# Six fused transformer stages on one core: a regrouped first stage, retention in four-head tiles, a joined shared expert, own PSUM banks in the second cross attention

**Profiler page.** The page is one execution under the profiler, slowest core; times in us unless marked ns, Lnnn a source line. Parts: engine busy times, 40 slices in busy tenths (PEclk is TensorE's granted clock), DMA queues, the critical chain, the costliest instruction groups (busy, mean ns, idle before and its releaser), DMA issues.

```text
span 105.6 us, 2282 instructions; the slowest of 8 cores (103.2 to 105.6 us)
## 1 busy us (share of the span) xinstructions
PE 97.6 (92%) x729; PEld 72.6 (69%) x729; DVE 56.9 (54%) x172; ACT 51.1 (48%) x110; POOL 19.9 (19%) x29
## 2 busy tenths in 40 slices
PE   4969999999999999998999999998999998989990
PEld 1357897787677777748998955985944775664570
DVE  3575352178858574625969752771464496043331
ACT  0504125954694557776775000389810454672080
POOL 0222002820252600269000021000402101302000
PEclk9999999999999999999999999999999999999999
DMA  1999999999999820000000000000000000000000
GB/s 37 128 248 199 254 394 381 328 306 318 317 350 346 323 106 0 0 6 0 0 3 0 6 0 0 0 0 0 0 6 3 0 0 0 6 6 0 0 0 25
DMA packets 2457, 10.81 MB, mean 102 GB/s; under 512 B 276, under 2 KB 1037, under 8 KB 1805
## 3 DMA queue, kind: packets, MB, share of 16 engines
q1 hardware_dynamic: 2013, 9.85, 29.2%
q10 hardware_dynamic: 432, 0.81, 4.1%
HBM read 10.60 MB, written 0.07 MB: 101 GB/s over the span
## 4 chain that ended last, share of the span: by engine, by line
PE 76%; DVE 8%; issue 5%; ACT 4%; DMA 2%; POOLq 1%; DVEq 0%; ACTq 0%
PE psum L328 41%; PE psum L547 5%; PE psum L506 3%; PE psum L492 3%; PE psum L640 3%; PE psum L556 3%; PE psum L346 3%; PE psum L524 3%; DMA x_sb<-x 2%; DVE nmax L897 2%; PE psum L495 2%; PE psum L342 2%; PE psum L707 2%; PE psum L352 1%; PE psum L358 1%
## 5 line engine op out<-in xcount | busy, mean ns | idle before, releaser
L328 PE MATMUL psum<-warm_b 128*128 128x512 bf16 (+1 forms) x71 | 19.4, 408 | 1.7 <-DVE warm_b L794 1.5
L328 PEld LDWEIGHTS psum<-warm_b 128*128 128x128 bf16 x71 | 7.1, 105 | 8.9 <-issue 4.5
L1324 POOL TENSOR_TENSOR rstd<-ag,half_n 128x1 f32<-128x1 f32 x6 | 3.2, 541 | 36.0 <-DVE ag L779 31.8
L1123 ACT ACT_TABLE_LOAD x6 | 7.7, 1283 | 2.6 <-DVE v L808 2.5
L328 PE MATMUL psum<-hT,moe_sb 128*128 128x128 f32 (+1 forms) x68 | 8.4, 278 | 0.0
L1363 POOL TENSOR_TENSOR p_s<-p_c,p_l 128x512 f32<-128x512 f32 x4 | 5.1, 1276 | 16.2 <-ACT p_l L1212 13.9
L328 PEld LDWEIGHTS psum<-hT,moe_sb 128*128 128x128 f32 (+1 forms) x68 | 7.8, 189 | 0.1
L769 DVE TENSOR_TENSOR o_t<-psum,inverse 128x128 f32<-128x128 f32 x12 | 3.0, 287 | 9.0 <-ACT inverse L1224 7.9
L897 DVE TENSOR_REDUCE nmax<-psum 128x4 f32<-128x992 f32 x6 | 7.1, 1186 | 0.5 <-PE psum L475 0.5
L769 DVE TENSOR_TENSOR arena<-psum,rows_sb 128x512 f32<-128x512 f32 (+1 forms) x8 | 4.5, 558 | 4.6 <-PE psum L328 4.5
L328 PEld LDWEIGHTS psum<-hT,xat_sb 128*128 128x128 f32 x48 | 5.5, 192 | 1.2 <-issue 1.2
(11 more groups left out here) (228 smaller groups left out, 203.4 us busy)
## 6 DMA issues: line engine op xcount, KB each, us to landing
ret_sb<-ret SPq DMA_DIRECT2D x1, 2048.0 KB, 27.5
xat_sb<-xat SPq DMA_DIRECT2D x3, 512.0 KB, 10.2
xat_sb<-xat SPq DMA_DIRECT2D x1, 1280.0 KB, 13.6
down_sb<-down SPq DMA_DIRECT2D x1, 1152.0 KB, 22.7
moe_sb<-moe SPq DMA_DIRECT2D x1, 1104.0 KB, 16.2
moe_sb<-moe SPq DMA_DIRECT2D x1, 1024.0 KB, 19.4
rows_sb<-rows SPq DMA_DIRECT2D x1, 632.0 KB, 11.1
xat_sb<-xat ACTq DMA_DIRECT2D x1, 512.0 KB, 7.4
```

Of the source, the lines that this page charges most:

```text
L328: return mm(out, w, m, start=True, stop=True)
L1123: A(warm[:, at:at + 1], ones_f[0:1, 0:1], func)
L1324: P.tensor_tensor(rstd[:, 0:1], ag[:, 1:2], half_n[:], ALU.pow).then_inc(s["ln_rstd"], 1)
```

**Old kernel.**

| what | value |
|---|---|
| time, median of 3 runs | 107.03 us (106.53 to 107.17) |
| profiled execution | 107.12 us, span of its slowest core 105.6 us (cores 103.2 to 105.6) |
| granted TensorE clock, by core | 0.967 to 1.0 |
| TensorE busy | 97.6 us (92%), x729, of it `keep_warm` and other bf16 products on `warm_b` 19.4 us |
| VectorE busy | 56.9 us (54%) |
| ScalarE busy | 51.1 us (48%) |
| GpSimd busy | 19.9 us (19%) |
| chain that ended last | PE 76%, DVE 8%, issue 5%, ACT 4%, DMA 2% |
| DMA | 10.81 MB, all landed in the first 15 of 40 slices |

**Computes.**

```python
# L0_attn: linear attention, 16 heads of 8
kernel = lambda z: jax.nn.elu(z) + 1.0
Q, K, V = kernel(x @ Wq.T + bq), kernel(x @ Wk.T + bk), x @ Wv.T + bv     # each split in heads
Z = 1.0 / (jnp.einsum('bthd,bhd->bth', Q, K.sum(axis=1)) + 1e-06)
out = jnp.einsum('bthd,bhde->bthe', Q, jnp.einsum('bthd,bthe->bhde', K, V)) * Z[..., None]
return out.reshape(b, t, DIM) @ Wo.T + bo

# L0_xattn (16 heads of 64, mask, layer norm behind), L1_xattn (8 heads of 64, half rotation of k_x)
sim = jnp.einsum('bhid,bhjd->bhij', q, k)         # k, v: context rows and the tokens themselves
out = jnp.einsum('bhij,bhjd->bhid', softmax(sim), v)
return out.reshape(b, m, INNER) @ Wo

# L0_ffn: 32 experts, 8 taken, inner width 64, and one shared expert
shared = jnp.dot(silu(jnp.dot(x, Wg_s) + bg_s) * (jnp.dot(x, Wu_s) + bu_s), Wd_s) + bd_s
down = jnp.einsum('eti,eih->eth', gate * up, Wd) + bd[:, None, :]
routed = jnp.einsum('te,eth->th', w_full, down)
return shared + routed

# L1_attn: retention, 8 heads of 128; rope on the first 64 columns of each head
rot = jnp.stack([-x2, x1], axis=-1).reshape(xr.shape)   # x1, x2: even and odd columns
q_or_k = jnp.concatenate([xr * cos + rot * sin, xp], axis=-1)
Q, K, V = jax.nn.silu(Q), jax.nn.silu(K), jax.nn.silu(V)
A = jnp.einsum('bhqc,bhkc->bhqk', Q, K) * D             # D: decay, lower triangle
out = (jnp.swapaxes(A, -2, -1) @ V).sum(axis=1)         # then a group norm, 16 groups

# L1_ffn: ternary linear, gelu, ternary linear
```

**Change tried.** First stage: three clearings and a cast leave the place between the statistics and the first normalisation (two to GpSimd, the cast ahead of the input's wait); the block mask gets a DMA of its own on ScalarE's queue; the reciprocal of the denominators becomes Ln and Exp on ScalarE; the bias of the output projection, the mask's column, and two of four context key products are issued at other places; the transpose of the next normalisation no longer waits ahead for all of it. Cross attentions: the last unit's two parts are added by VectorE into `p_t`, so that its row sums take one product for each half; in the second, unit 1 and the accumulations use other banks, and the residual is laid before the stage. Experts: the gate and up products of the shared expert are one, its down product and that of the experts' biases are one, and eight warming products become three. Retention: q and k are laid out as even columns, then odd ones, so the swapped projections go; scores of a head are a kept product of 64 rows and two rotated products of 32 rows, summed in a bank for each head; the order is by four heads.

```diff
 MOE, NMOE = columns(("wr", E), ("wg_s", EI), ("wu_s", EI), ("wg", E * EI), ("wu", E * EI))
-DOWN, NDOWN = columns(("bd", D), ("wd_s", D), ("wd", EPAIRS * D))
+DOWN, NDOWN = columns(("rest", D), ("wd", EPAIRS * D))
...
 XAT1, NXAT1 = columns(("k", 512), ("ks", 512), ("v", 512), ("q", 512), ("o", 512))
-RET, NRET = columns(("q_swap", 512), ("q_rot", 512), ("q_kept", 512), ("k_swap", 512), ("k_rot", 512), ("k_kept", 512),
-                    ("v", 1024))
+RET, NRET = columns(("q_rot", 512), ("k_rot", 512), ("q_kept", 512), ("k_kept", 512), ("v", 1024))
...
         t_cos, t_sin, t_rot = ([cut(2 * n + i) for i in range(2)] for n in range(3))
-        r_even, r_odd = ([cut(2 * n + i).rearrange("p (h t) -> p h t", h=4) for i in range(2)] for n in (3, 4))
-        r_heads = (r_even, r_odd)
-        SCORES = (2, 3, 5, 6)
+        r_rot, r_kept = ([cut(2 * n + i).rearrange("p (h t) -> p h t", h=4) for i in range(2)] for n in (3, 4))
+        SCORES = (2, 3, 4, 5, 6, 7, 0, 1)
...
+        def scores_bank(a, u):
+            return 0 if a == 1 and u == 1 else 2 + 2 * (u % 2)
...
         def sums_in(a, u):
-            return bank(1 if u == UNITS[a] - 1 else 7, 2 * S)
+            last = u == UNITS[a] - 1
+            return bank(((7, 1), (4, 5))[a][last], 2 * S)
...
-            b = 0 if u == UNITS[a] - 1 and i else 6
+            last = u == UNITS[a] - 1
+            b = ((6, 0), (2, 3))[a][i] if last else 6
...
                 load(mrow8[at:at + 1, :], mask_d, "mask_in")
-            piece(lin, lin_d, LIN, "block", "experts", "block_in")
+            piece(lin, lin_d, LIN, "wo", "experts", "block_in")
...
             tr(bank(4, S2), cn[:], ident[0:S2, 0:S2]).then_inc(s["cx_turned"], 1)
-            keep_warm(BANK + 2 * S, 6)
+            keep_warm(2 * BANK + 2 * S, 6)
...
             lay(bank(0, D), x[:])
-            lay_bias(bank(0, D), "bo", start=False)
-            pe.wait_ge(s["mask_row"], 2)
-            one(bank(5, 1, slice(0, S2)), mrow[0:1, :], ones_b[0:1, 0:1]).then_inc(s["mask_col"], 1)
+            keep_warm(BANK, 6)
...
-            def context_keys(g):
-                for i in range(4):
+            pe.wait_ge(s["mask_row"], 2)
+            one(bank(3, 1, slice(0, S2)), mrow[0:1, :], ones_b[0:1, 0:1]).then_inc(s["mask_col"], 1)
+            lay_bias(bank(0, D), "bo", start=False)
+            def context_keys(g, some=range(4)):
+                for i in some:
...
                     last = one(bank(5 + g)[:, i * S2:(i + 1) * S2], part(xat0, XAT0, "k", (4 * g + i) * 128, 128), c0T[:])
-                last.then_inc(s["cx_k0"], 1)
+                    if i == 3:
+                        last.then_inc(s["cx_k0"], 1)
...
             pe.wait_ge(s["cx_gain"], 1)
-            pe.wait_ge(s["mask_ok"], 1)
...
             pe.wait_ge(s["k0_in"], 16)
-            context_keys(0)
+            context_keys(0, (0, 1))
...
             pe.wait_ge(s["block_in"], 16)
-            pe.wait_ge(s["la_o"], 2)
+            pe.wait_ge(s["la_o"], 1)
...
             add_to(bank(0, D), o_T[:], part(lin, LIN, "wo")).then_inc(s["la_out"], 1)
+            context_keys(0, (2, 3))
...
             context_values(0, 7)
+            pe.wait_ge(s["mask_ok"], 1)
...
                     if a == 1 and u == 1:
-                        pe.wait_ge(s["at_max"], n + 1)
+                        pe.wait_ge(s["at_max"], n)
...
                         pe.wait_ge(s["at_added"], added_no(a, u) + 1)
-                        parts = ((p_s, S),)
+                        p = p_s
...
                     else:
-                        pe.wait_ge(s["at_probs"], n + 1)
-                        parts = ((p_c[u % 2], S2), (p_l[u % 2], S))
-                    for i, (p, rows_) in enumerate(parts):
-                        for h, half in enumerate(halves):
-                            last = mm(sums_in(a, u)[half, :], ones_f[0:rows_, 0:HD],
-                                      p[0:rows_, 2 * h * S:2 * (h + 1) * S], start=(i == 0), stop=(i == len(parts) - 1),
-                                      skip_group_check=True)
+                        pe.wait_ge(s["at_joined"], a + 1)
+                        p = p_t
+                    for h, half in enumerate(halves):
+                        last = one(sums_in(a, u)[half, :], ones_f[:, 0:HD], p[:, 2 * h * S:2 * (h + 1) * S])
...
                             pe.wait_ge(s["cx_v1_out"], 1)
-                    if n:
+                    if n and not (a == 1 and u == 1):
...
                         pe.wait_ge(s["at_normed"], pair_no(a, p) + 1)
-                        last = mm(bank(2, D), o_t[:, p, :], part(w, table, "o", p * D, D), start=(a == 0 and p == 0),
+                        last = mm(projected_in(a), o_t[:, p, :], part(w, table, "o", p * D, D), start=(a == 0 and p == 0),
...
                         sums(u - 1)
-                if a == 1:
-                    lay(bank(2, D), res[3][:])
-                else:
+                if a == 0:
...
             lay_bias(bank(6, E), "br")
-            keep_warm(4 * BANK, 7)
...
             pe.wait_ge(s["ln_var"], EXPERTS + 1)
-            keep_warm(4 * BANK, 7)
+            keep_warm(3 * BANK, 7)
...
                 else:
-                    last = one(bank(b + j % 2, S, slice(0, EI)), part(moe, MOE, name + "_s"), hT[:])
+                    last = one(bank(b + j % 2, S), part(moe, MOE, "wg_s", 0, 2 * EI), hT[:])
...
             pe.wait_ge(s["mo_w"], 1)
-            one(bank(0, S, slice(0, 3 * E)), w_3[:], ident_b[:]).then_inc(s["mo_wt"], 1)
+            one(bank(0, S, slice(0, 3 * E)), w_3[:], ident_b[:])
+            tr(bank(0, 2 * S, slice(0, E))[:, S:], w_all[:], ident).then_inc(s["mo_wt"], 1)
...
             hidden("wg", QUADS)
-            hidden("wu", QUADS)
...
             pe.wait_ge(s["mo_h"], 4 * QUADS + 1)
-            mm(bank(7, D), hid_s[:], part(down, DOWN, "wd_s")[0:EI, :], start=False, stop=False, skip_group_check=True)
-            mm(bank(7, D), w_f[:], part(down, DOWN, "bd")[0:3 * E, :], start=False, stop=False, skip_group_check=True)
+            mm(bank(7, D), tail[:], part(down, DOWN, "rest"), start=False, stop=False, skip_group_check=True)
...
             h_ready(RETENTION)
-            for kind, first in (("q", 1), ("k", 4)):
-                for b, name in enumerate(("swap", "rot", "kept")):
-                    for p in range(4):
-                        last = one(bank(first + b)[:, p * S:(p + 1) * S], part(ret, RET, f"{kind}_{name}", p * 128, 128),
-                                   hT[:])
-                    last.then_inc(s["re_" + kind], 1)
+            for b, name in ((1, "q_rot"), (6, "k_rot"), (2, "q_kept"), (3, "k_kept")):
+                for p in range(4):
+                    last = one(bank(b)[:, p * S:(p + 1) * S], part(ret, RET, name, p * 128, 128), hT[:])
+                last.then_inc(s["re_" + name], 1)
...
             one(bank(7), hT[:], part(ret, RET, "v", 0, BANK)).then_inc(s["re_v"], 1)
-            pe.wait_ge(s["re_qrot"], 1)
+            pe.wait_ge(s["re_qrot"], 2)
...
-            for i, b in enumerate(SCORES):
-                if i < 2:
-                    pe.wait_ge(s["re_qs"], 3 + i)
-                    pe.wait_ge(s["re_ks"], 3 + i)
-                for p in range(2):
-                    h = 2 * (i // 2) + p
-                    last = one(bank(b)[:, p * S:(p + 1) * S], r_heads[i % 2][0][:, h, :], r_heads[i % 2][1][:, h, :])
+            def head_scores(h, tile, rows_, i, first):
+                return mm(bank(SCORES[h], S), tile[0][rows_, i, :], tile[1][rows_, i, :], start=first,
+                          stop=False, skip_group_check=True)
+            def four_scores(g):
+                for h in range(4 * g, 4 * g + 4):
+                    head_scores(h, r_kept, halves[h % 2], h // 2, True)
+                pe.wait_ge(s["re_qrs"], 1)
+                pe.wait_ge(s["re_krs"], 1)
+                for odd in range(2):
+                    for i in range(4):
+                        last = mm(bank(SCORES[4 * g + i], S), r_rot[0][32 * i:32 * i + 32, 2 * odd + g, :],
+                                  r_rot[1][32 * i:32 * i + 32, 2 * odd + g, :], start=False, stop=(odd == 1),
+                                  skip_group_check=True)
...
+            pe.wait_ge(s["re_qks"], 1)
+            pe.wait_ge(s["re_kks"], 1)
+            four_scores(0)
...
             pe.wait_ge(s["re_vs"], 2)
-            for i in range(len(SCORES)):
-                pe.wait_ge(s["re_ad"], i + 1)
-                for p in range(2):
-                    h = 2 * (2 * (i // 2) + p) + i % 2
-                    last = mm(bank(0, D), r_a[:, (2 * i + p) * S:(2 * i + p + 1) * S], r_v[:, h * D:(h + 1) * D],
-                              start=(i == 0 and p == 0), stop=(i == len(SCORES) - 1 and p == 1))
+            four_scores(1)
+            for h in range(RH):
+                pe.wait_ge(s["re_ad"], 1 + (h >= 4) + (h >= 6))
+                last = mm(bank(2, D), r_a[:, h * S:(h + 1) * S], r_v[:, h * D:(h + 1) * D], start=(h == 0),
```

(124 more changed lines are left out.)

29 lines of the change are left out of this document (17 added, 12 removed).

**After the run.** New time over old: 0.9397, so faster.

| what | before | changed |
|---|---|---|
| time, median | 107.05 us (106.53 to 107.17, 4 runs) | 100.50 us (100.26 to 100.75, 4 runs) |
| ratio | | 0.9397, 95% interval 0.9358 to 0.9436 |
| profiled execution | 107.12 us, cores 103.2 to 105.6 | 100.26 us, cores 97.5 to 98.7 |

The change saves 6.55 us. In some runs of every kernel the cores of one die run a few per cent slower; the times are medians of all runs, the ratios compare undisturbed runs only. The head of the page of the changed kernel: span, TensorE's busy time, and the chain that ended last, by engine.

The account below looks back on a forecast made before the run. The prediction took in-order TensorE, with 76% of the chain of waits, as the bound. Savings of 2.2, 1.8, 0.8, 0.3, 0.5 and 1.1 sum to 6.7 us; with about 0.5 kept back: 100.8 us, between 99.5 and 102.9.

Parts of the forecast that it names:

- 0.5 of it held back: Whole kernel: about 0.5 us of the 6.7 us sum kept back against new waits.
- six places: First stage, retention, warming before the experts, experts, first and second cross attention: 6.7 us saved in sum.
- First stage, forecast 2.2: First stage: earlier first normalisation, output projection near 13.1 instead of 14.8, next transpose 15.7 instead of 18.06; 2.2 us saved.
- The other 1.5: First stage beyond the clearings' 0.7: denominators on ScalarE, output projection ahead of half the context keys.
- Retention, forecast 1.8: Retention: eight of 24 two-pass projections go, group norm starts at 74.9 instead of 76.7; 1.8 us saved.
- The rival that 32-row products don't overlap at all: Retention: 16 products cost 0.22 each, no gain; with new waits and lower clock about 107.3 us; no separate chance given.
- Experts, forecast 0.3: Experts, taken as TensorE-bound: two products less and one transpose more; 0.3 us saved.
- Warming ahead of the experts, forecast 0.8: Before the experts' transpose: five warming products less; its input was ready at 46.1, it ran at 47.0; 0.8 us saved.
- the first cross attention's last sums, forecast 0.5: End of the first cross attention: last sums halved from 1.04, part lost to the bank wait; 0.5 us saved.
- Second cross attention, forecast 1.1: Second cross attention: one maximum fewer to wait for, residual off the tail, last values freed from first normalisation; 1.1 us saved.
- What was feared and didn't come: Earlier stages run into the loads of values and queries; GpSimd holds up VectorE (32-column subtraction 1.16 at 49.25); toward about 107.3 us.

**Why the prediction was right in its sum and wrong in its parts.**

The kernel before took 107.05 us; the changed one was forecast at 100.8 and took 100.50. The sum of the forecast's savings was 6.7 us (0.5 of it held back), the traces show 6.60 on the slowest core. Four of the terms were mis-sized, two each way, and the largest had the wrong cause. That the sum came out so close is in part luck.

- **The main cause.** TensorE's queue was shortened at six places. Five of the savings are the same on every core, 0.72 and 0.98 us about the experts, 1.39 in retention, 0.42 and 0.67 in the two cross attentions; together 4.18 us. With the whole first stage put back as it was, the kernel still took 4.2 us less than the kernel before beside it (104.53 against 108.73). The other 2.42 us are the first stage, and most of them are time that the slowest core no longer spends at the lower clock level. The experts' 0.98 came back when their joined products alone were undone, and 0.98 of retention's 1.39 came when only the swapped projections were left out of the kernel before; 0.72, 0.42 and 0.67 are read from the two traces and weren't tried one by one.
- **First stage, forecast 2.2, measured 2.42: the cause was wrong.** 0.7 was forecast for the clearings taken out of the way of the first normalisation, and 0.66 is what came and what returned when they were put back. The other 1.5 was forecast from the new order of TensorE's products and from the reciprocal on ScalarE. Measured 1.76 on the slowest core, but mostly not from that: with order, reciprocal and the mask's DMA put back, the stretch between the first two transposes is 9.18 us on a core at 2.4 GHz throughout, against 8.97 with the change, and 10.46 to 10.75 against 10.12 or 10.18 on cores whose clock rose between 9.8 and 11 us. So they are worth 0.2 to 0.6 us at a like clock. The step that failed is the price of the products moved out of the way: it was read from the slowest core as if that were their cost, eight fp32 passes in 1.83 us, while on another core of the same execution they took 0.97. The forecast times came true (output projection near 13.1, measured 12.91; transpose at 15.7, measured 15.40), but for another reason: the slowest core before ran at 1.2 GHz until nearly 17 us, the slowest changed one only until between 10 and 11. Over all traces, 16 of 24 cores were at 1.2 GHz in the output projection with the old order and warming, and none of 32 with the new. With only the warming added to the kernel before, two cores of eight stayed low and the time didn't move (108.94 against 108.73); with only the added warming taken out of the changed kernel, 7 of 16 cores were low and the longest stretch was 12.88 us.
- **What is shown of the clock and what isn't.** Shown: the level by core, and that with order and warming together no output projection was at the lower level, in four executions. They don't bring the higher level to all cores from the start: five of the eight cores of the changed kernel were at 1.2 GHz until 10 to 11 us, and their stretch is 1.15 us longer for it (10.12 against 8.97). The Trainium skill, page TensorE: Matmul & The Clock Gate, section What's actually happening, says that the engine falls to 1.2 GHz when idle and rises to 2.4 when it has been busy of late. The trace agrees in direction: on one core without the added warming the engine ran at the higher level from 5.5 to 11 us, with waits of 0.71 and 0.75 us ahead of its products at 8.79 and 10.21, and did those from 11.3 us on at the lower level. Which wait is decisive isn't shown, nor which of the reordered parts matters, and an idle time of 0.93 us ahead of the first transpose alone did no harm.
- **Retention, forecast 1.8, measured 1.39.** The mechanism held: leaving out only the eight swapped projections from the kernel before shortened the stretch from 11.90 to 10.92, which is 0.98 of the 1.39. The term mis-sized is what TensorE does after the scores of the first four heads. Counted from the first projection, the forecast had VectorE done after 5.5 us, ScalarE after 6.2 and those scores after 7.0; measured 5.45, 6.17 and 7.05. From there to the last product it had 2.9 us (71.8 to 74.7) and the trace shows 3.3 (67.04 to 70.31): 0.65 and 0.66 for the 64-row and the 32-row products of the other four heads, and 1.98 for the values. The rival that 32-row products don't overlap at all (0.22 each, no gain) was far off: eight of them, two passes each, take 0.73.
- **Experts, forecast 0.3, measured 0.98.** The forecast counted two products less and one transpose more, at the price of full ones. The weight loads show that a product of another shape among full ones also costs 0.1 to 0.2 us at most of its changes: with the two joins undone, four passes more made the stretch 0.98 us longer on every core (14.23 against 13.25), not the 0.3 of the count. The Trainium skill, page TensorEngine Tiling (Array Packing), section Key Properties, states that changing the tiling mode drains the engine; the rows agree for three changes, with gaps of 0.11 to 0.18 us around such products, and show none at a fourth, from 96-row products to a full one. That the gaps are that drain is an inference.
- **Warming ahead of the experts, forecast 0.8, measured 0.72; the first cross attention's last sums, forecast 0.5, measured 0.42.** Both as reckoned: three warming products ended at 43.0, and the transpose at 43.16 waited for VectorE's `xn`, no longer for them.
- **Second cross attention, forecast 1.1, measured 0.67.** The forecast's path was the last values, which no longer wait for the first normalisation, and they did come 1.06 us sooner (10.43 us behind `hT` instead of 11.49). But they no longer ended last: the last normalisation waited for the inverse of the row sums and came only 0.39 us sooner (11.90 behind `hT` instead of 12.29). That chain stayed serial: the sums waited 0.52 us for the addition that the change put on VectorE and ended at 86.40, Ln started at 86.56, Exp at 87.08, the normalisation at 87.67. The other 0.27 is the shorter tail, as only the last pair's projection is left behind the normalisation.
- **What was feared and didn't come.** In the first comparison no product waited for the loads of values or queries; in a second comparison the context values waited 0.36 us for theirs on one core. VectorE's 32-column subtraction was held up less (0.54 instead of 1.16 us), and made no difference to the length of the stage: with the joins undone and the subtraction still at 0.54, the stage is as long as before (14.23).

**What to carry to other kernels.**

Before a product's time is taken from a trace, compare the same row on another core or later in the span: passes of 0.23 us beside others of 0.11 are a clock level, not a cost, and a granted clock of 1.00 doesn't rule that level out on a core that hasn't risen yet. On eight cores, the time is that of the slowest, so what shortens only the worst core's stretch pays, and what leaves two cores late doesn't; judge it by the longest stretch over many cores, and judge the rest by stretches between fixed events, which here mostly repeat within 0.05 us at an equal granted clock while whole runs moved by 2. Joining small products of odd shapes into a full one saves the changes of shape as well as the passes.

**What else the runs showed of the hardware.**

- The same kernel took 0.9397 of the kernel before in one comparison and 0.9565 (0.949 to 0.964) in another. In the second, two cores were granted 0.81 to 0.84 of the clock from 20 to 35 us and four more for part of that time, and the first cross attention took up to 25.7 us instead of 24.0. So the change saved 4.6 us there (102.67 against 107.28) and not 6.55. A longer stage at a reduced clock was also seen once in retention: in the kernel before with added warming, two cores at a granted 0.88 from 70 to 80 us took 12.5 us for it instead of 11.90.
- In four kernels (clearings back, first stage undone, experts undone, order undone) the statistics behind the second cross attention began 0.25 to 0.38 us later after the same last product than in the changed kernel, on all eight cores alike, though that part was untouched. The changed kernel (its repeat, core 7), then the one with the experts undone (core 3), in the timeline:

```profile
87.72 0.30 DVE L1104 BATCH_NORM_STATS2 st<-psum 128x6 f32<-128x128 f32 x1 [0.74 <-PE psum L564]
```

```profile
89.57 0.30 DVE L1103 BATCH_NORM_STATS2 st<-psum 128x6 f32<-128x128 f32 x1 [1.09 <-PE psum L564]
```

The wait for the projection is 1.09 instead of 0.74 us. These kernels differ in the number of instructions ahead of it; the cause wasn't tried and stays open. A change of a few instructions can so move the time by 0.3% at a place that has nothing to do with it.
